# Eight layers on one core: linear attention's products kept in the accumulators, V as rounded triples, expert weights split ahead

### Which function is being tuned?

```
linear attention (16 heads of 16):
  Q = relu(x wq')/4 ; K = relu(x wk')/4 ; V = x wv' ; U = silu(x wu')
  O = Q (K' V)  per head ;  O = O / max(|O| / 4, 1e-12) * U ;  out = O wo'
golden experts (8), top-8 experts (32, hidden 96):
  out = sum_e weight[t,e] * (silu(x Wg_e) * (x Wu_e)) Wd_e
differential attention (16 heads, two halves of 64 for q and k, 128 for v):
  a = softmax(q1 k1' / 8) - lam * softmax(q2 k2' / 8) ;  out = groupnorm(a v) Wo
  lam = exp(lq1.lk1) - exp(lq2.lk2) + 0.8
```

### Which lines change?

- *Linear attention.* The o products go two tiles to a bank into banks 0 to 3 and stay there; ScalarE squares a bank at a time from it. A one-column `Sqrt` on the tile `table` stands before the squares. Root, inverse and gating go by halves of four tiles; the first tile of a half is gated in two VectorE steps, for the other three POOL multiplies `u_tok` by the inverse norm and VectorE multiplies once, from the bank. `wo` is split in the opening. Transposes, `o_hi`, `o_lo`, the output product (into banks 4 to 7) and the `Closing` follow in the same block; "fin0" is gone.
- *Experts.* `d_hi` and `d_lo` of chunks 0 and 1 are made before the turns' multiplies. Top-8's first two groups of weights are loaded in grouped attention's closing; its softmax is normalised before the turns.
- *4-bit layer.* Its `Closing` makes no `x_feat`.
- *Differential attention.* V is a `product3` for both heads of a pair, two tiles of 128 tokens a job, 256 columns, one job a unit; POOL splits the V weights (`split_v`). Units go by sequence, then head. The opening takes K and Q of units 0 and 1 into banks 4 to 7, then two score tiles, then two V jobs. `v_tok` lies where `x_feat` was, `lam_in` in `ctx_tok`.

The diff's core:

```diff
     def load(self, sp):
         sp.dma_start(self.t["w_router"][:], self.env.src["L1_ffn_wg"]).then_inc(self.sem["small_loaded"], 16)
+        for g in range(2):
+            self.load_group(sp, g, g)
...
+                pool.wait_ge(u_read, NT)
+                for half in range(2):
+                    pool.wait_ge(inverted, half + 1)
+                    for t in range(4 * half + 1, 4 * half + 4):
+                        nc.gpsimd.tensor_tensor(of_heads(u_tok[:, t, :]), of_heads(u_tok[:, t, :]), rnorm_of(t), ALU.mult).then_inc(u_scaled, 1)
...
-                pe.wait_ge(t_low_made, job - 1)
+                pe.wait_ge(t_low_made, job)
...
-                    if t >= 2:
-                        pe.wait_ge(o_read, t - 1)
                     for c in range(DC):
-                        last = nc.tensor.matmul(bank[t % 2][:, c * P:(c + 1) * P], q_feat[:, c, t * P:(t + 1) * P],
+                        last = nc.tensor.matmul(o_of(t)[:, c * P:(c + 1) * P], q_feat[:, c, t * P:(t + 1) * P],
                                                 kv[:, t // QT, c, :], start=True, stop=True)
-                    last.then_inc(o_made, 1)
-                for j in range(4):
-                    half, c = j // 2, j % 2
+                    if t % 2:
+                        last.then_inc(o_made, 1)
+                pe.wait_ge(u_read, NT)
+                pe.wait_ge(const_made, 2)
+                keep_busy(nc, env, bank[7], 10)
+                for b in range(4, 8):
+                    nc.tensor.matmul(bank[b], env.identb[:], env.blank[:], start=True, stop=False)
+                def transposes(half):
                     pe.wait_ge(gated, 4 * half + 4)
-                    for i in range(4):
-                        last = nc.tensor.transpose(bank[2 + j][:, i * P:(i + 1) * P],
-                                                   o_tok[:, 4 * half + i, c * P:(c + 1) * P], ident[:])
-                    last.then_inc(o_transposed, 1)
+                    for c in range(DC):
+                        for i in range(4):
+                            last = nc.tensor.transpose(bank[2 * half + c][:, i * P:(i + 1) * P],
+                                                       o_tok[:, 4 * half + i, c * P:(c + 1) * P], ident[:])
+                        last.then_inc(o_transposed, 1)
+                def products(tiles):
+                    pe.wait_ge(o_low, 2 * (tiles[0] // 4) + 2)
+                    for t in tiles:
+                        tok = slice(t * P, (t + 1) * P)
+                        for c in range(DC):
+                            last = product3(nc, acc(t), (o_hi[:, c, tok], o_lo[:, c, tok]), (wo_hi[:, c], wo_lo[:, c]), start=False,
+                                            stop=t % 2 == 1 and c == DC - 1)
+                        if t % 2:
+                            last.then_inc(projected, 1)
+                transposes(0)
+                products((0, 1))
+                transposes(1)
+                products((2, 3))
+                products((4, 5, 6, 7))
+                close.tensor(pe)
...
+                def invert(half):
+                    dve.wait_ge(rooted, half + 1)
+                    steps.do(dve, nc.vector.tensor_scalar(norm[:, half_norm(half)], norm[:, half_norm(half)], 1e-12, None, ALU.max))
+                    nc.vector.reciprocal(rnorm[:, half_norm(half)], norm[:, half_norm(half)]).then_inc(inverted, 1)
+                def gate_first(half):
+                    t = 4 * half
+                    dve.wait_ge(inverted, half + 1)
+                    nc.vector.tensor_tensor(of_heads(o_tok[:, t, :]), of_heads(o_of(t)), rnorm_of(t), ALU.mult).then_inc(scaled, 1)
+                    dve.wait_ge(scaled, half + 1)
+                    nc.vector.tensor_tensor(o_tok[:, t, :], o_tok[:, t, :], u_tok[:, t, :], ALU.mult).then_inc(gated, 1)
+                def gate(t):
+                    dve.wait_ge(u_scaled, t // 4 * 3 + t % 4)
+                    nc.vector.tensor_tensor(o_tok[:, t, :], o_of(t), u_tok[:, t, :], ALU.mult).then_inc(gated, 1)
+                def lower(half):
+                    for c in range(DC):
+                        dve.wait_ge(o_high, 2 * half + c + 1)
+                        nc.vector.tensor_tensor(o_lo[:, c, half_cols(half)], bank[2 * half + c], o_hi[:, c, half_cols(half)].bitcast(F32),
+                                                ALU.subtract).then_inc(o_low, 1)
+                for b in range(3):
+                    sums(b)
+                invert(0)
+                sums(3)
                 dve.wait_ge(u_read, NT)
-                for t in range(NT + 1):
-                    if t < NT:
-                        heads = o_tok[:, t, :].rearrange("p (h e) -> p h e", e=HD)
-                        nc.vector.tensor_tensor(heads, heads, rnorm[:, t * HEADS:(t + 1) * HEADS].unsqueeze(2).to_broadcast([P, HEADS, HD]),
-                                                ALU.mult).then_inc(scaled, 1)
-                    if t > 0:
-                        dve.wait_ge(scaled, t)
-                        nc.vector.tensor_tensor(o_tok[:, t - 1, :], o_tok[:, t - 1, :], u_tok[:, t - 1, :], ALU.mult).then_inc(gated, 1)
-        finish_layer(nc, env, "fin0", DC, o_feat, wo_t, out=env.out if env.last == 1 else None)
+                gate_first(0)
+                for t in (1, 2, 3):
+                    gate(t)
+                invert(1)
+                gate_first(1)
+                lower(0)
+                for t in (5, 6, 7):
+                    gate(t)
+                lower(1)
+                close.vector(dve)
...
-                self.down_high(act, k - 2, q - 2, down_w)
+                if not (isinstance(k, int) and k < 4):
+                    self.down_high(act, k - 2, q - 2, down_w)
...
-            if self.started(k, 2):
+            if self.started(k, 4):
                 self.down_low(pool, k - 2, q - 2, down_w)
+        for k in range(2):
+            self.down_low(pool, k, k, down_w)
...
-        finish_layer(nc, env, "fin5", HC, hidden, down_t, out=env.out if env.last == 6 else None)
+        finish_layer(nc, env, "fin5", HC, hidden, down_t, out=env.out if env.last == 6 else None, whole=False)
...
+            k_bank = lambda unit: bank[4 + 2 * unit] if isinstance(unit, int) and unit < 2 else bank[7]
+            q_bank = lambda unit: bank[5 + 2 * unit] if isinstance(unit, int) and unit < 2 else bank[7]
+            v_bank = lambda job: bank[4 + job] if isinstance(job, int) and job < 2 else bank[7]
...
-                        sp.wait_ge(proj_made, i * (4 * PROJ) + (slot + 1) * 2 * PROJ)
+                        sp.wait_ge(q_made, i * TURN + (slot + 3))
+                        sp.wait_ge(v_split, i * DC + DC)
                         pre.load_head(sp, i * 2 + (slot + 2), slot)
...
+                def split_v(pair):
+                    both = lambda a, c: a[:, c].rearrange("p (h e) -> p h e", h=2)
+                    for c in range(DC):
+                        nc.gpsimd.tensor_tensor(both(wv_hi, c), raw_v(c), pre.t["zeros"][:].to_broadcast([P, 2, HD]),
+                                                ALU.add).then_inc(v_rounded, 1)
+                    for c in range(DC):
+                        pool.wait_ge(v_rounded, pair * DC + (c + 1))
+                        nc.gpsimd.tensor_tensor(both(wv_lo, c), raw_v(c), both(wv_hi, c).bitcast(F32), ALU.subtract).then_inc(v_split, 1)
+                split_v(0)
                 with pool.Fori(0, PAIRS - 1) as i:
                     for slot in range(2):
-                        pool.wait_ge(proj_made, i * (4 * PROJ) + (slot + 1) * 2 * PROJ)
+                        pool.wait_ge(q_made, i * TURN + (slot + 3))
                         pre.split_head(pool, i * 2 + (slot + 2), slot, i * 48 + 96)
+                    pool.wait_ge(v_made, i * TURN + TURN)
+                    pool.wait_ge(mixed_made, i * TURN + (TURN - 1))
+                    split_v(i + 1)
...
+                def project_v(job, m):
+                    for k in range(2):
+                        t = 2 * m + k
                         for c in range(DC):
-                            last = product3(nc, bank[7], (w_hi[:, slot, j // 2, c], w_lo[:, slot, j // 2, c]),
-                                            (env.x_hi[:, c, cols], env.x_lo[:, c, cols]), start=c == 0, stop=c == DC - 1)
-                    else:
-                        for k in range(4):
-                            t = 4 * half + k
-                            for c in range(DC):
-                                last = nc.tensor.matmul(bank[7][:, k * P:(k + 1) * P], x_feat[:, c, t * P:(t + 1) * P],
-                                                        w[:, slot, 2, c, :], start=c == 0, stop=c == DC - 1)
-                    last.then_inc(proj_made, 1)
+                            last = product3(nc, v_bank(job)[:, k * D:(k + 1) * D],
+                                            (env.x_hi[:, c, t * P:(t + 1) * P], env.x_lo[:, c, t * P:(t + 1) * P]),
```

(37 more changed lines are left out.)

230 lines of the change are left out of this document (126 added, 104 removed).

### What does the profiler show before the change?

How to read it: one execution, slowest core, us unless ns; L and a number is a source line. 1 busy time by engine, 2 the same in 40 slices (tenths; PEclk the granted TensorE clock), 3 DMA queues, 4 the chain that set the end, 5 groups by cost and what they waited for, 6 DMA issues and landing times. The chain is left out here.

```text
span 1733.6 us, 28089 instructions
## 1 busy us (share of the span) xinstructions
PE 1569.3 (91%) x9914; PEld 1297.7 (75%) x9914; DVE 1059.9 (61%) x2033; ACT 879.3 (51%) x1964; POOL 467.5 (27%) x527
## 2 busy tenths in 40 slices
PE   7789989999999889998788789789999999997987
PEld 6568868788789778886466467568888888876966
DVE  2664446566575444444577632367878788786965
ACT  3343335565564333333567444256666666665634
POOL 0044534254252055453735041010101001001300
PEclk9799999999999889998899988789999999998999
DMA  4141101000000643310445020100000000001000
GB/s 121 35 130 50 49 24 45 19 0 18 0 1 1 184 118 98 97 49 1 67 56 64 11 75 1 52 19 10 19 9 18 18 9 18 9 1 51 2 1 25
DMA packets 76101, 68.24 MB, mean 39 GB/s; under 512 B 32176, under 2 KB 67208, under 8 KB 76016
## 3 DMA queue, kind: packets, MB, share of 16 engines
q1 hardware_dynamic: 71312, 62.73, 13.6%
q0 software_dynamic: 4704, 4.40, 2.1%
HBM read 56.46 MB, written 1.21 MB: 33 GB/s over the span
## 5 line engine op out<-in xcount | busy, mean ns | idle before, releaser
L2384 ACT ACTIVATE diff_att_probs<-psum,diff_att_neg_max 128x512 f32<-128x512 f32 x256 | 174.7, 696 | 27.5 <-DVE diff_att_neg_max L2446 27.5
L2446 DVE TENSOR_REDUCE diff_att_neg_max<-psum 128x2 f32<-128x1024 f32 x128 | 153.3, 1219 | 24.6 <-PE psum L2284 24.6
L1285 POOL TENSOR_TENSOR gqa_att_probs<-gqa_att_probs,gqa_att_inv_sum 128x128 f32<-128x128 f32 (+3 forms) x128 | 88.3, 721 | 161.6 <-DVE gqa_att_inv_sum L1419 161.6
L2305 PE MATMUL psum<-diff_att_v_tok,diff_att_mixed_t 128*128 128x128 f32 x1024 | 126.4, 277 | 0.8 <-ACT diff_att_mixed_t L2390 0.8
L2305 PEld LDWEIGHTS psum<-diff_att_v_tok,diff_att_mixed_t 128*128 128x128 f32 x1024 | 123.3, 194 | 4.4 <-issue 1.8
L485 POOL TENSOR_TENSOR ahead_w_hi<-ahead_w,ahead_zeros 128x512 fp32r<-128x512 f32 x16 | 16.7, 1041 | 382.1 <-DMA ahead_w<-in_L_attn_Wv 382.1
L905 POOL TENSOR_TENSOR top_scaled<-top_scaled,top_wb 128x512 f32<-128x512 f32 x48 | 65.5, 1369 | 116.9 <-DVE top_scaled L884 87.5
L1380 ACT ACTIVATE gqa_att_probs<-psum,gqa_att_neg_max 128x128 f32<-128x128 f32 (+3 forms) x128 | 66.7, 526 | 55.3 <-DVE gqa_att_neg_max L1413 55.2
L2458 DVE SCALAR_TENSOR_TENSOR diff_att_mixed<-diff_att_probs,diff_att_ratio 128x512 f32<-128x512 f32 x128 | 87.7, 748 | 1.1
L1696 POOL DMA_DIRECT2D mla_att_q_own<-mla_att_parts x144 | 71.3, 504 | 55.7 <-PE psum L1781 51.5
L884 DVE TENSOR_TENSOR top_scaled<-top_gate,psum 128x512 f32<-128x512 f32 x48 | 32.9, 687 | 86.4 <-PE psum L101 64.6
(11 more groups left out here) (496 smaller groups left out, 4862.1 us busy)
## 6 DMA issues: line engine op xcount, KB each, us to landing
top_wb<-top_w_dram SPq DMA_DIRECT2D x16, 384.0 KB, 3.9
golden_wb<-golden_w_dram SPq DMA_DIRECT2D x8, 512.0 KB, 4.9
top_wb<-top_w_dram SPq DMA_DIRECT2D x16, 256.0 KB, 4.2
mla_att_k_feat<-mla_att_parts SPq DMA_DIRECT2D x56, 64.0 KB, 4.6
mla_att_q_own<-mla_att_parts POOLq DMA_DIRECT2D x112, 32.0 KB, 3.9
top_w_nat<-in_L_ffn_w SPq DMA_DIRECT2D x16, 192.0 KB, 3.0
top_w_nat<-in_L_ffn_v SPq DMA_DIRECT2D x16, 192.0 KB, 4.2
top_down_w<-in_L_ffn_w SPq DMA_DIRECT2D x1, 3072.0 KB, 14.6
```

What stands on the lines that cost most here:

```text
L1285: last = nc.gpsimd.tensor_tensor(tile, tile, inv_sum[:, s, qt:qt + 1].to_broadcast([P, (qt + 1) * P]), ALU.mult)
L2305: last = nc.tensor.matmul(bank[6][:, qt * P:(qt + 1) * P], mixed_t[:, u % 2, kt, qt * P:(qt + 1) * P], v_tok[:, slot, b * QT + kt, :], sta ...
L2384: last = nc.scalar.activation(probs[:, qt, m, :], bank[2 * (qt % 2) + m], ACT.Exp, bias=neg_max[:, qt, m:m + 1], accum_out=row_sum[:, qt, ...
L2446: nc.vector.tensor_reduce(neg_max[:, qt, :], psum[:, 2 * (qt % 2):2 * (qt % 2) + 2, :], AX.X, ALU.max, negate=True).then_inc(maxed, 1)
```

### What were the times without the change?

| | us |
|---|---|
| runs (3): median, lowest, highest | 1726.96, 1724.66, 1730.8 |
| the profiled execution, its span | 1735.35, 1733.6 |
| TensorE busy (share of the span) | 1569.3 (91%) |
| VectorE, ScalarE, POOL busy | 1059.9, 879.3, 467.5 |
| mean granted TensorE clock | 0.953 |

### What was expected?

TensorE was taken as full in differential attention's loop, elsewhere waiting on copies, a table load, POOL subtractions and one shared PSUM bank. Terms -6.8 - 5.3 - 6.3 - 21.4 - 15.9 = -55.7 from 1726.96 gave 1671 us, range 1657 to 1690.

### Did it help?

New time over old: 0.9709, so faster.

The changed kernel takes **1678.77 us** (median of 4 runs, 1675.68 to 1680.93), the kernel before 1728.88 in the same comparison (4 runs, 1724.66 to 1733.18): ratio **0.9709**, 95% interval 0.9677 to 0.974. The forecast was 1671, the range 1657 to 1690. The profiled execution took 1675.68 us, 59.7 less than the profiled one of before; the medians differ by 50.1.

The account below looks back on a forecast made before the run.

Parts of the forecast that it names:

- Part 1: Linear attention's tail: fewer copies, earlier table load, shorter gating, no block switch; second L154 near 66, -6.8 us.
- The `wo_lo` subtraction: Linear attention: this subtraction now comes before the q products and costs +0.7 us.
- the worse bound: Linear attention's tail: the last 36 output products run at the 1.2 GHz level, leaving a gain of -2.5 us.
- Part 2: Golden experts: `d_lo` made ahead of the multiplies removes TensorE's 4.00 us wait and the low clock after it, -5.3 us.
- Part 3: Top-8 experts: the 8.37 us wait shrinks to 2.6, low clock after it stays; -6.3 us, bounds -4 to -8.5.
- the earlier weight loads I cost at nothing: Top-8: loading expert weights earlier costs nothing, since the router's matmuls on TensorE cover the loads.
- Part 4: Differential attention's opening and the closing before it: first scores at 1110.0, first turn at 1125.9, -21.4 us.
- my bound of -15: Differential attention's opening: smaller gain if V0, V1 and their splits stand in the chain at the low clock.
- Part 5: Differential attention's loop: V job 1.44 us instead of 1.99, 0.55 a turn over 29 turns, -15.9 us.
- the loop keeps its period: Differential attention's loop: the chain from scores to mix is the bound, V's saving becomes waits; 1687 us, chance 0.18.
- The slower rival: Differential attention's loop: POOL's splits fall on the mix, 5.0 us per hit turn, up to 1741 us; chance 0.03.
- The expert waits stay: Golden and top-8: `d_hi` comes late and POOL's multiplies queue behind it, both gains vanish; 1683 us, chance 0.05.

Follow-up runs that it names:

- the last run of all: Changed kernel with 14 fillers instead of 8 per whole closing and a third `h`/`d` slot for the last chunk in both gated expert layers: 1663.74 us, ratio 0.9649.
- the second trace of before: The kernel before, unchanged, profiled once more: 1727.25 us (one run).
- the run with the old parts: Changed kernel with differential attention and the closing before it put back as they were: 1707.46 us, ratio 0.9888.

### Why was the prediction right, and where its terms were off?

The direction and each of the five mechanisms held. The sizes, in us, from the profiled pair and from the other traces:

| term | predicted | profiled pair | other traces |
|---|---|---|---|
| 1, linear attention's tail | -6.8 | -8.1 | -4.7 to -7.0 |
| 2, golden | -5.3 | -5.3 | -5.4 to -7.3 |
| 3, top-8 | -6.3 | -9.7 | -5.2 to -8.9 |
| 4, opening to the first turn | -21.4 | -21.5 | -13.9 to -16.9 |
| 5, 29 turns | -15.9 | -10.9 | -10.5 |
| elsewhere | 0 | -4.4 | |
| sum | -55.7 | -59.9 | |

"Other traces" are, for 1 to 3, the undone part against all runs that keep it (linear attention 64.56 to 66.89, golden 167.42 to 169.38, top-8 231.22 to 234.93, the last run of all left out); for 4, the second trace of before and the run with the old parts (44.53 and 45.09) against all runs with the new opening and closing (28.16 to 30.65); for 5, the second trace of before against the changed kernel (400.37 - 389.91). The second trace of before has 177.80 for golden, 3.15 more than the first, so that part 2 can be as much larger in an execution.

**Part 1** held. From K'V's first product to the mark it takes 24.95 instead of 33.03; the terms behind K'V had summed to 7.5. The `wo_lo` subtraction, +0.7, is paid too and only hidden in this pair by an earlier `w_lo`. In four of the runs with the new tail the stretch from K'V takes 26.21 to 26.50 (granted clock from the o products to the mark 0.92 in the run with V cut, 1.00 in the changed kernel): part of the worse bound. The gating went as reasoned, and POOL kept pace: VectorE's three products that read one operand from PSUM (L809) take 1.07 at 50.77, half of it beside POOL (to 49.38 + 1.96 = 51.34), and 1.07 again at 54.64, when POOL is done.

**Part 2** held as worked out: no wait, clock at the upper level, 5.3. **Part 3** was mis-sized at "so 2.6 us of wait stay": the wait is 1.37, and 0.80 to 2.26 in the other runs with early loads. It ended 1.25 us before my figure because POOL's multiplies began earlier after the mark (587.14 - 550.13 = 37.01; 38.26 in before's trace). The second trace of before has 36.53, so that much of this is scatter between executions; a share of "the earlier weight loads I cost at nothing" is not shown. And "the low clock after it too" did not come true here: the fillers behind the short wait ran at 0.26 each. It did in the run with the old differential attention, at 0.50 behind 2.26. What the level is worth can be read off: from the fillers to the mark it is 191.8 to 192.8 in the four traces where they ran at the lower one, and 189.7 to 190.8 in the nine others (without the last run). So 7.0 of the 9.7 are the earlier start of the fillers, and 2.7 lie behind it.

**Part 4** met its number almost exactly (first turn 30.65 after the mark; by the forecast 30.63), and this is half an accident. The forecast of the new opening was right, step by step: the lam load released the splits, and the first scores came at 14.96 (by the forecast 14.73); the other runs that keep the opening and the closing have 28.16 to 29.03 for the first turn. The old opening, though, was longer in that one trace than it usually is. Clock 0.62 had told me that much of those 43.70 us was the lower level; I took it as a property of the opening's waits, and it was one of that execution. By the second trace and the run with the old parts the gain is 14 to 17, at or just outside my bound of -15. This is most of what separates the profiled pair from the medians: the second trace of before is 8.1 us below the first, and 7.6 of them lie here (the other stages differ by up to 3.2 either way and nearly cancel).

**Part 5** failed at "The new one is 12 fp32r matmuls of 256 columns; ... 0.120 each: 1.44". The old 1.99 was read from the start of V to the start of the scores, and so held a change of stream; the new 1.44 was twelve bare matmuls. Measured in the same way the new job is 1.61, and 1.99 - 1.61 = 0.38 is what the turn lost. The run with the job cut in two prices such a change at 0.19. It was not the chain from scores to mix: the rival "the loop keeps its period" is refuted, TensorE has no idle at the head of a turn, and 0.87 of slack is left where 0.70 was forecast.

**The slower rival** was real as a mechanism and wrong in its price. I had let each of the four mix steps grow by the whole 1.1 us that a VectorE subtraction lost beside POOL; the four together grow by 1.26, less the slack that is 0.4, and the clock does not fall. One hit costs 0.87, spread over two turns, instead of 5.0. By this price even 29 hits would cost some 25 us (an estimate), half of what the change gains. The rule on the shared port pair that I weighed (the Trainium skill, "SBUF — State Buffer", "Who interferes with whom") agrees with these rows in kind: the mix, which reads two SBUF tiles, is slowed, 2.74 to 4.00, and the products from PSUM are not. "The expert waits stay" is refuted by both rows of L1030.

The rest, -4.4, has no edit behind it: grouped attention -1.9, the 4-bit layer -1.8 (81.7 or 83.4 in every run, whichever parts it has) and the loop's last two turns -1.2, less small losses elsewhere. The median came to 1678.77 and not 1671: 1.9 of the 7.8 us is before's own median, 1728.88 in this comparison where I had taken 1726.96, and parts 4 and 5 were some 4 to 8 and 5 too large, of which the other terms made up for about half. The interval of the ratio is itself 11 us wide, so this account rests on the traces and not on the medians.

### What carries over to other kernels?

Measure the old and the new form of a piece of work between the same two marks, with the changes of stream at its ends in both or in neither. Where a stage ran at the lower level of the clock, read it in a second execution before counting its length as the stage's own. An early position on a queue that others wait for (POOL's `d_lo`), and one more slot at a loop's end, are cheap, and each pays its wait and then the clock behind it.

### What did the runs show of the hardware that was not expected?

- The granted clock differs at the same place between executions of one program: 0.61 and 0.83 over the same 85 instructions of the old opening, which makes 6.5 us of difference to the first scores.
- The length of a wait alone does not tell whether the level falls: behind 3.40 us in one run the fillers took 0.27 each, behind 2.26 at the same place in another 0.50, and behind the same 1.95 eight transposes took 1.14 in one run and 1.97 in another.
- A change of TensorE's stream between the V products and the scores costs some 0.19 us with nothing waited for.
- VectorE and POOL slow each other, both sides: the mix by 1.26, POOL's four operations by 1.34 while they overlap.
